# Composing two weight matrices in passes of 264 and 384 columns instead of 392 and 256

## The edit

`RB` goes from 256 to 384 and `RA` from 392 to 264. The first pass then holds the 136 small columns and j tile 0; the second holds j tiles 1, 2 and 3. The loads and casts follow: each of the four chunks of `s1` is 904 instead of 1032 elements per partition, and `m2b` is 384 columns for each chunk instead of 256. The copies and low parts of j tile 1 (`take_j1`, `hi_j1`, `lo_j1`) are now taken out of the second pass's banks, in instructions of their own.

```diff
9.36 2.51 -16,7 +16,7 9.36 2.51
 SM = ER + E
 M2W = SM + D
 JW = D // 2
-RB = JW
+RB = D - P
 RA = M2W - RB
 S1W = D + ER
 NS = S1W // P
9.36 2.51 -75,18 +75,18 9.36 2.51
             return ctx.enter_context(nc.semaphore(name))
 
 
-        s1_w = sb("s1", [P, KC * (S1W + RA)], f32)
-        s1_wh, s1_wl = sb("s1_h", [P, KC * (S1W + RA)], f32r), sb("s1_l", [P, KC * (S1W + RA)], f32r)
-        s1, s1_h, s1_l = [t[:].rearrange("p (k c) -> p k c", k=KC) for t in (s1_w, s1_wh, s1_wl)]
-        xs, xs_h, xs_l = [t[:, 0:4 * 2 * HT].rearrange("p (s k c) -> p s k c", s=4, k=2) for t in (s1_w, s1_wh, s1_wl)]
+        s1_w = sb("s1", [P, 4 * 2 * HT], f32)
+        s1_wh, s1_wl = sb("s1_h", [P, 4 * 2 * HT], f32r), sb("s1_l", [P, 4 * 2 * HT], f32r)
+        s1, s1_h, s1_l = [t[:, 0:KC * (S1W + RA)].rearrange("p (k c) -> p k c", k=KC) for t in (s1_w, s1_wh, s1_wl)]
+        xs, xs_h, xs_l = [t[:].rearrange("p (s k c) -> p s k c", s=4, k=2) for t in (s1_w, s1_wh, s1_wl)]
 
         terms = s1_w[:, 0:8 * HT].rearrange("p (n c) -> p n c", c=HT)
 
         m2b_w = sb("m2b", [P, KC * RB], f32)
         m2b_wh, m2b_wl = sb("m2b_h", [P, KC * RB], f32r), sb("m2b_l", [P, KC * RB], f32r)
         m2b, m2b_h, m2b_l = [t[:].rearrange("p (k c) -> p k c", k=KC) for t in (m2b_w, m2b_wh, m2b_wl)]
-        mj0 = m2b
-        g1_h, g1_l = [t[:].rearrange("p (h c) -> p h c", h=HALVES) for t in (m2b_wh, m2b_wl)]
+        mj0 = m2b_w[:, 0:KC * JW].rearrange("p (k c) -> p k c", k=KC)
+        g1_h, g1_l = [t[:, 0:HALVES * HT].rearrange("p (h c) -> p h c", h=HALVES) for t in (m2b_wh, m2b_wl)]
         g2_h, g2_l = sb("g2_h", [P, HALVES, HT], f32r), sb("g2_l", [P, HALVES, HT], f32r)
         gt_h, gt_l = (g1_h, g2_h), (g1_l, g2_l)
 
9.36 2.51 -144,6 +144,7 9.36 2.51
         a_done, b_done = sem("a_done"), sem("b_done")
         a_hi, a_lo = sem("a_hi"), sem("a_lo")
         m11_out, m21_out, m12_out = sem("m11_out"), sem("m21_out"), sem("m12_out")
+        mj1_out = sem("mj1_out")
         m22_hi, j1_hi, b_free = sem("m22_hi"), sem("j1_hi"), sem("b_free")
         s_sum, s_hi, s_lo = sem("s_sum"), sem("s_hi"), sem("s_lo")
         t_sum, t_hi, t_lo = sem("t_sum"), sem("t_hi"), sem("t_lo")
9.36 2.51 -217,7 +218,14 9.36 2.51
 
             def hi_a(d):
                 act.wait_ge(a_done, d + 1)
-                nc.scalar.copy(cw_h[:, d, SM:], ps[:, d, 0:RA]).then_inc(a_hi, 1)
+                nc.scalar.copy(cw_h[:, d, SM:SM + RA], ps[:, d, 0:RA]).then_inc(a_hi, 1)
+
+            def take_j1(a, b, bank):
+
+                nc.scalar.copy(mj0[:, a:b, P:JW], ps[:, bank:bank + b - a, 0:P]).then_inc(mj1_out, 1)
+
+            def hi_j1(a, b, bank):
+                nc.scalar.copy(cw_h[:, a:b, C0 + P:], ps[:, bank:bank + b - a, 0:P]).then_inc(j1_hi, 1)
 
             def hi_x(h, c):
                 act.wait_ge(in_x[h], 16)
9.36 2.51 -262,7 +270,7 9.36 2.51
             for d in range(2):
                 hi_a(d)
                 act.wait_ge(a_lo, d)
-                nc.scalar.copy(mj0[:, d, :], ps[:, d, SM:RA]).then_inc(m11_out, 1)
+                nc.scalar.copy(mj0[:, d, 0:P], ps[:, d, SM:RA]).then_inc(m11_out, 1)
             for d in range(2, NS):
                 hi_a(d)
             act.wait_ge(in_m1, 16)
9.36 2.51 -270,15 +278,20 9.36 2.51
             hi_x(0, 0)
             hi_x(0, 1)
             act.wait_ge(b_done, 2)
-            nc.scalar.copy(m12[:], ps[:, BANK_B[0]:BANK_B[1] + 1, 0:RB]).then_inc(m12_out, 1)
+            take_j1(0, 2, BANK_B[0])
+            nc.scalar.copy(m12[:], ps[:, BANK_B[0]:BANK_B[1] + 1, P:RB]).then_inc(m12_out, 1)
+            hi_j1(0, 2, BANK_B[0])
             act.wait_ge(a_lo, 4)
-            nc.scalar.copy(mj0[:, 2:4, :], ps[:, 2:4, SM:RA]).then_inc(m21_out, 1)
+            nc.scalar.copy(mj0[:, 2:4, 0:P], ps[:, 2:4, SM:RA]).then_inc(m21_out, 1)
             hi_x(1, 0)
             act.wait_ge(b_done, 4)
-            nc.scalar.copy(zb_h[:, 0:2, :], ps[:, BANK_B[2]:BANK_B[3] + 1, 0:RB]).then_inc(m22_hi, 1)
+            take_j1(2, 4, BANK_B[2])
+            hi_j1(2, 4, BANK_B[2])
+            nc.scalar.copy(zb_h[:, 0:2, :], ps[:, BANK_B[2]:BANK_B[3] + 1, P:RB]).then_inc(m22_hi, 1)
             hi_x(1, 1)
             act.wait_ge(b_done, NS)
-            nc.scalar.copy(zb_h[:, 2, :], ps[:, BANK_B[4], 0:RB]).then_inc(j1_hi, 1)
+            hi_j1(4, 5, BANK_B[4])
+            nc.scalar.copy(zb_h[:, 2, :], ps[:, BANK_B[4], P:RB]).then_inc(m22_hi, 1)
             hi_s(1)
             hi_t(1)
             take_small(0)
9.36 2.51 -341,13 +354,16 9.36 2.51
                 dve.wait_ge(a_hi, d + 1)
                 if d < 2:
                     dve.wait_ge(m11_out, d + 1)
-                lo(cw_l[:, d, SM:], ps[:, d, 0:RA], cw_h[:, d, SM:]).then_inc(a_lo, 1)
+                lo(cw_l[:, d, SM:SM + RA], ps[:, d, 0:RA], cw_h[:, d, SM:SM + RA]).then_inc(a_lo, 1)
 
             def lo_x(h, c):
                 dve.wait_ge(in_x[h], 16)
                 dve.wait_ge(x_hi, 2 * h + c + 1)
                 lo(xt_l[:, h, 2 * c:2 * c + 2, :], xt[:, h, 2 * c:2 * c + 2, :],
                    xt_h[:, h, 2 * c:2 * c + 2, :]).then_inc(x_lo, 1)
+
+            def lo_j1(a, b, bank):
+                lo(cw_l[:, a:b, C0 + P:], ps[:, bank:bank + b - a, 0:P], cw_h[:, a:b, C0 + P:]).then_inc(b_free, 1)
 
             def lo_s(n, m):
                 dve.wait_ge(s_hi, m)
9.36 2.51 -452,22 +468,28 9.36 2.51
             lo_x(0, 1)
             dve.wait_ge(m11_out, 2)
             dve.wait_ge(m12_out, 1)
+            dve.wait_ge(mj1_out, 1)
             minus(mt[:, 0], m12[:], mj0[:, 0:2, :]).then_inc(t_sum, 1)
+            dve.wait_ge(j1_hi, 1)
+            lo_j1(0, 2, BANK_B[0])
             dve.wait_ge(s_sum, 1)
             minus(xs[:, 1], xs[:, 0], xt[:, 0, 0:2, :]).then_inc(s_sum, 1)
-            m22 = ps[:, BANK_B[2]:BANK_B[3] + 1, 0:RB]
+            m22 = ps[:, BANK_B[2]:BANK_B[3] + 1, P:RB]
             dve.wait_ge(m22_hi, 1)
             dve.wait_ge(t_sum, 1)
             minus(mt[:, 1], m22, mt[:, 0]).then_inc(t_sum, 1)
             lo_x(1, 0)
             minus(mt[:, 2], m22, m12[:]).then_inc(t_sum, 1)
-            lo(zb_l[:, 0:2, :], m22, zb_h[:, 0:2, :]).then_inc(b_free, 1)
+            lo(zb_l[:, 0:2, :], m22, zb_h[:, 0:2, :])
+            lo_j1(2, 4, BANK_B[2])
             dve.wait_ge(t_sum, 2)
             dve.wait_ge(m21_out, 1)
+            dve.wait_ge(mj1_out, 2)
             minus(mt[:, 3], mj0[:, 2:4, :], mt[:, 1]).then_inc(t_sum, 1)
             lo_x(1, 1)
-            dve.wait_ge(j1_hi, 1)
-            lo(zb_l[:, 2, :], ps[:, BANK_B[4], 0:RB], zb_h[:, 2, :]).then_inc(b_free, 1)
+            dve.wait_ge(m22_hi, 2)
+            lo(zb_l[:, 2, :], ps[:, BANK_B[4], P:RB], zb_h[:, 2, :])
+            lo_j1(4, 5, BANK_B[4])
             minus(xs[:, 2], xt[:, 0, 0:2, :], xt[:, 1, 0:2, :]).then_inc(s_sum, 1)
             dve.wait_ge(s_sum, 2)
             minus(xs[:, 3], xt[:, 0, 2:4, :], xs[:, 1]).then_inc(s_sum, 1)
9.36 2.51 -654,7 +676,7 9.36 2.51
 
 
             pe.wait_ge(m12_out, 1)
-            pe.wait_ge(b_free, 2)
+            pe.wait_ge(b_free, 3)
             p1(0)
             p5(0)
             p6(0)
```

## What the kernel has to compute

```python
def cond(x, ids, W, Wr, A, B):             # layer 1: 8 experts of rank 16
    base = x @ W.T
    logits = x @ Wr.T + 5.0 * one_hot(ids)
    topw, topi = top_k(logits, 2)
    gates = sum(one_hot(topi) * softmax(topw))
    h = einsum('btd,erd->bter', x, A)
    return base + 2.0 * einsum('bter,bte,eor->bto', h, gates, B)

def ffn(x, W_base, b_base, W_router, A, B): # layer 2: the same form, a bias, gates by its own router
    ...

x = x + ffn(cond(x, ids, ...), ...)         # (8, 128, 512) float32
```

## Where the time went without the edit

| | before |
|---|---|
| median of 3 runs | 74.14 us (73.6 to 74.15) |
| the profiled execution | 73.65 us |
| its span | 71.9 us |
| granted TensorE clock | full (1.0) |
| TensorE matmuls busy | 68.2 us (95%), 399 instructions |
| VectorE busy | 51.1 us (71%), 127 instructions |
| ScalarE busy | 32.8 us (46%), 59 instructions |
| chain that ended last | TensorE 91%, DMA 4%, ScalarE 1% |
| DMA rate in the slices from 5.4 to 14.4 us | 392 to 433 GB/s |

### Its profile

The page is one execution under the profiler, slowest core; times in us unless marked ns, Lnnn a source line. Parts: engine busy times, 40 slices in busy tenths (PEclk is TensorE's granted clock), DMA queues, the critical chain, the costliest instruction groups (busy, mean ns, idle before and its releaser), DMA issues.

```text
span 71.9 us, 1122 instructions
## 1 busy us (share of the span) xinstructions
PE 68.2 (95%) x399; PEld 59.3 (83%) x399; DVE 51.1 (71%) x127; ACT 32.8 (46%) x59; POOL 10.9 (15%) x15
## 2 busy tenths in 40 slices
PE   5989999999999999999999999999999999999950
PEld 2268999999999999999888878977888888888940
DVE  0070779479999999999999864695979342089920
ACT  5254675589989992694545035030033170000050
POOL 4000000000000000000000029950000599200000
PEclk9999999999999999999999999999999999999999
DMA  0999999970000000000000000000000000009875
GB/s 8 301 267 392 399 400 425 433 302 23 0 0 0 0 5 0 0 0 9 0 0 0 0 0 0 0 5 0 0 0 0 0 9 0 0 0 374 324 290 180
DMA packets 3173, 7.45 MB, mean 104 GB/s; under 512 B 608, under 2 KB 992, under 8 KB 2912
## 3 DMA queue, kind: packets, MB, share of 16 engines
q1 hardware_dynamic: 3168, 7.38, 27.4%
HBM read 5.28 MB, written 2.10 MB: 103 GB/s over the span
## 4 chain that ended last, share of the span: by engine, by line
PE 91%; DMA 4%; ACT 1%; issue 0%
PE ps L507 25%; PE ps L509 24%; PE ps L508 24%; PE ps L625 5%; PE ps L629 4%; PE ps L628 4%; DMA s<-in_s 4%; PE ps L595 2%; PE ps L605 2%; ACT s_h L256 1%; PE ps L607 1%; ACT xt L316 1%
## 5 line engine op out<-in xcount | busy, mean ns | idle before, releaser
L196 POOL TENSOR_TENSOR xt<-xt,s 128x512 f32<-128x512 f32 x8 | 10.1, 1291 | 50.1 <-DVE gated L406 50.1
L331 DVE TENSOR_TENSOR s_l<-s,s_h 128x1024 fp32r<-128x1024 f32 (+5 forms) x11 | 10.0, 932 | 3.1 <-ACT s_h L256 3.0
L252 ACT COPY s<-ps 128x512 f32<-128x512 f32 x8 | 4.7, 587 | 15.0 <-PE ps L509 15.0
L507 PE MATMUL ps<-cw,xt_h 128*128 128x272 f32 x32 | 9.3, 289 | 0.0
L508 PE MATMUL ps<-cw,xt_h 128*128 128x272 f32 x32 | 9.2, 288 | 0.0
L509 PE MATMUL ps<-cw,xt_l 128*128 128x272 f32 x32 | 9.2, 287 | 0.0
L421 DVE SCALAR_TENSOR_TENSOR xt<-ps,bias,xt 128x512 f32<-128x512 f32 x7 | 5.0, 748 | 3.4 <-PE ps L509 3.4
L256 ACT CAST s_h<-s 128x256 fp32r<-128x256 f32 (+4 forms) x7 | 4.5, 668 | 4.0 <-DMA s<-in_s 3.9
L508 PEld LDWEIGHTS ps<-cw,xt_h 128*128 128x128 f32 x32 | 6.0, 189 | 0.0
L507 PEld LDWEIGHTS ps<-cw,xt_h 128*128 128x128 f32 x32 | 6.0, 188 | 0.0
L509 PEld LDWEIGHTS ps<-cw,xt_l 128*128 128x128 f32 x32 | 6.0, 188 | 0.0
(11 more groups left out here) (121 smaller groups left out, 170.6 us busy)
## 6 DMA issues: line engine op xcount, KB each, us to landing
xt<-in_xt SPq DMA_DIRECT2D x2, 1024.0 KB, 9.5
out<-xt SPq DMA_DIRECT2D x7, 256.0 KB, 2.0
s<-in_s SPq DMA_DIRECT2D x2, 516.0 KB, 6.0
m2b<-in_m2b SPq DMA_DIRECT2D x1, 512.0 KB, 7.2
s<-in_s SPq DMA_DIRECT2D x1, 324.0 KB, 4.7
m<-in_m SPq DMA_DIRECT2D x1, 272.0 KB, 7.4
s<-in_s SPq DMA_DIRECT2D x1, 260.0 KB, 2.7
s<-in_s SPq DMA_DIRECT2D x1, 256.0 KB, 2.8
```

Source lines behind the costliest of these rows:

```text
L196: nc.gpsimd.tensor_tensor(result[:, h, j, :], result[:, h, j, :], terms[:, n, :], ALU.add).then_inc(x_plus, 1)
L252: nc.scalar.copy(terms[:, n, :], ps[:, bank, :]).then_inc(term_out, 1)
L331: return nc.vector.tensor_tensor(out, whole, hi.bitcast(f32), ALU.subtract)
L507: nc.tensor.matmul(out, lhs[0], rhs[0], start=start, stop=False, skip_group_check=again)
```

## Forecast, written ahead of the run

TensorE was taken to set the end, with its first pass now waiting for input: last chunk ready near 10.9 us plus 12.3 us ends the second pass near 23.2 against 22.40, hence +0.8 us, 74.9 us, range 74.3 to 75.5.

## Timing with the edit

The kernel now needs 2.0% more time.

The changed kernel took 75.44 us (median of 6, 75.03 to 76.34) against 73.77 us (73.53 to 74.15) for the kernel before on the same chip: a ratio of 1.0195, 95% interval 1.0161 to 1.023, so it is slower by about 2%. The ratio leaves out the execution of 76.34 us, which lay over 1.5% above the fastest of the same kernel. The profiled execution took 75.09 us, with a span of 73.3 us where it was 71.9.

The account below looks back on a forecast made before the run.

Parts of the forecast that it names:

- A fed TensorE gains nothing from moving columns: Both passes: 264 columns cost 0.121 us, 384 cost 0.175; per pair the sum stays 0.296 us.
- TensorE now waits in the first pass, in small waits spread over four chunks: First pass: a quarter's 15 matmuls take 1.8 us instead of 2.7, and input doesn't come that fast.
- The time is set by the last chunk: First pass: last chunk lands about 0.6 us earlier, its low part ends near 10.9 (before 11.87), and TensorE waits for it.
- The landing itself: Input loads: 64 KB less in each of four chunks at some 410 GB/s lands the last one near 8.8 us.
- From the last chunk's product to the end of the second pass 12.3 us: From 10.9 us, 15 matmuls of 0.121 and 60 of 0.175 take 12.3 us; second pass ends near 23.2, before 22.40.
- The earlier start is swallowed: Start of first pass: shorter first load and cast start it some 0.2 us earlier, but the waits swallow this.
- Nothing behind the second pass gives it back, and the new copies don't set the end: After the passes: j tile 1's parts add about 1 us to VectorE; gates end at 42.45, TensorE reaches transposes 0.8 after 43.00.
- On the other side: Strongest counter-case, first pass: smaller low parts free VectorE, waits all but vanish, earlier start counts, 73.9 us; no separate chance given.
- The sum: Whole kernel: second pass ends near 23.2 against 22.40 and nothing behind gives it back, hence +0.8 us, 74.9 us.

## Looking back

### Why the prediction was right, and which step was off

The main cause of the slower time: the first pass runs while the input still comes in, and with 264 columns it has too little work per chunk to cover the way of the next one. The matmuls of a chunk take 1.80 us instead of 2.67, but the input doesn't come that much faster, and TensorE's time above its own pace in the first pass grew from 0.58 to 2.42 us, nearly all of it waiting, while the columns taken out of it are paid in full later (the second pass takes 10.49 us instead of 7.06). The wait that set the time was the one for chunk 2: its cast began at 8.01 us (8.21 before), its low part was ready at 10.17, and TensorE started on it at 10.21; from there on it never waited. Without the loads of chunks 2 and 3 the changed kernel fell from 75.44 to 74.40 us and the kernel before stayed (74.20 against 73.85 in the same runs, ratio 1.003 with 1 inside its interval). With TensorE in both kernels held until all high and low parts of the first pass's input were ready, the gap of 1.67 us came down to 0.2 us, once above and once below the kernel before (81.03, or 80.67 with fewer warm-up matmuls, against 80.85).

- **A fed TensorE gains nothing from moving columns: right.** The forecast put 264 columns at 0.121 and 384 at 0.175 us; the traces have 1.80 / 15 = 0.120 and 10.49 / 60 = 0.175. Held back until all input was there, both passes took 17.8 us in the kernel before and 17.8 to 18.0 us in the changed one.
- **TensorE now waits in the first pass, in small waits spread over four chunks: right in kind.** It took 1.39, 0.32 and 0.71 us above pace in chunks 0, 1 and 2. For chunk 3 it did not wait. The forecast also took the kernel before to run without a gap from 4.08 us on; its chunks 0 and 1 already took 0.58 us above pace, which the columns of busy time don't show.
- **The time is set by the last chunk: it lands 0.6 us earlier, and TensorE goes on when its low part ends, near 10.9: this is the step that failed.** The low part of the last chunk ended at 9.06 + 2.25 = 11.31 us, but TensorE wasn't waiting for it. It was held by chunk 2, whose low part was ready at 10.17; the ten low matmuls of chunk 2 ran from 10.21 to 11.52, and only then did TensorE come to the last chunk, 0.21 us after that was ready. Had the last chunk landed as early as forecast, by this trace TensorE would still have come to it at 11.52. In the kernel before, too, the margin at chunk 2's low part (0.29 us) was smaller than the 0.8 us at the last chunk on which the forecast rested. With the casts and low parts of chunks 2 and 3 in two pieces, chunk 2's low matmuls started at 9.48, the last chunk's product at 10.99, and the kernel took 75.00 us instead of 75.44 (0.34 us between the two traces; the intervals of the times overlap).
- **The landing itself** was sized too early as well: the forecast took 64 KB less in each of four chunks at 410 GB/s. The cast of the last chunk began at 9.16 us instead of 9.47, 0.31 us earlier, and that of chunk 2 only 0.20 us earlier.
- **From the last chunk's product to the end of the second pass 12.3 us: right.** From the start of the last chunk's product at 11.52 to the end of the second pass at 23.81 it is 12.29 us. The end was missed by 0.6 us (forecast 23.2) because this stretch began at 11.52 and not at 10.9.
- **The earlier start is swallowed: right.** The first matmul came 0.38 us earlier (0.2 was forecast), and chunk 0 lost 1.39 us against 0.41 by its end.
- **Nothing behind the second pass gives it back, and the new copies don't set the end: right.** The end of the second pass moved by 1.41 us and the span by 1.4. The three low parts of j tile 1 (0.42, 0.41 and 0.28 us) are on VectorE, whose gates end at 42.30 + 1.29 = 43.59 while TensorE reaches the transposes at 44.36.
- **On the other side, the smaller low parts free VectorE and the waits all but vanish, 73.9 us: it didn't happen.** The low part of chunk 2 was what TensorE waited for.
- **The sum: +0.8 forecast, +1.4 in the spans, +1.67 in the medians.** The direction and the cause, a first pass that runs out of input, held; the start of the last chunk's product was put 0.6 us too early. The profiled execution, at 75.09 us, was one of the changed kernel's faster ones. That 75.44 us still lies inside the stated range, just under its end of 75.5, is in part luck: the forecast started from 74.14 us, the median of three executions before, and over six executions the kernel before took 73.77.

Not settled: how much earlier the smaller loads land. In the stretch from 3.70 to 9.16 us the DMA moved 324 GB/s in the trace of the changed kernel and 359 in that of the kernel before. But with TensorE held until the input was ready, the changed kernel had 368 GB/s and the kernel before 369, and the last cast began 0.45 us earlier (8.59 against 9.04), not far from the 0.6 us forecast. And in the held changed kernel with fewer warm-up matmuls it was 334 GB/s, with that cast at 9.60. With one trace of each kernel, a lower rate of the shorter rows (3,616 bytes instead of 4,128) can't be told from the way in which landings move from one execution to the next.

On the rate itself, the Trainium skill ("DMA: Bandwidth & Descriptors", section "Where 436 GB/s comes from") gives 435 GB/s as the ceiling of the sixteen ports into the on-chip memory, and says that for transfers from the chip's main memory a limit of about 358 GB/s for a core binds before it. The trace of the changed kernel comes near the first in a late stretch, with 432 GB/s from 11.52 to 13.32 us, and so is above the second; here the measurement decides. In the first two stretches of the first pass it lies under both, at 306 and 342.

### What to carry to other kernels

When a stage computes on input as it lands, its width is part of the overlap: work taken out of it isn't saved but moved behind the input, where it costs its full price. Before you narrow such a stage, read for every chunk, and for its high and its low part, how long it had been ready when the engine came to it (here 0.29 us at chunk 2's low part, 0.8 us at chunk 3), and compare that with the work taken out ahead of it (0.87 us for each chunk). Here the part with the least margin set the time, and it was not the last to land. And count the way of a chunk from landing to use (cast, low part, first matmul), not its arrival: cutting the cast and the low part of chunks 2 and 3 in two ended the second pass 0.34 us earlier here without one byte less.

### What the runs showed of the hardware

- **The same loads land at different times.** The cast of chunk 3 of the changed kernel began at 9.16 us in one execution, at 8.59 in the gated one, and at 9.60 in the gated one with fewer warm-up matmuls, with the same list of loads (gated: TensorE held until all of this input was cast and its low parts were made).
- **In some executions TensorE ran early matmuls at half pace, with the granted clock shown as 1.00.** In chunk 0 of the changed kernel four matmuls of 264 columns start 0.22 us apart, then the distance falls to 0.12:

```profile
5.38 0.42 PE L650 MATMUL ps<-s_l,s_h 128*128 128x264 f32 x1
5.60 0.42 PE L651 MATMUL ps<-s_h,s_l 128*128 128x264 f32 x1
5.82 0.39 PE L650 MATMUL ps<-s_l,s_h 128*128 128x264 f32 x1
6.04 0.29 PE L651 MATMUL ps<-s_h,s_l 128*128 128x264 f32 x1
6.17 0.28 PE L650 MATMUL ps<-s_l,s_h 128*128 128x264 f32 x1
```

  264 columns in 0.22 us are 1.2 GHz; in 0.12 us they are close to 2.4 GHz. Ahead of them TensorE had run its warm-up matmuls until 3.9 us and then five matmuls of chunk 0 with pauses for their casts. In the kernel before, the low matmuls of chunk 0 already start at the full pace, 0.18 us apart for 392 columns, from 5.30 us. Nor does it belong to the narrower matmuls: with chunks 2 and 3 cast in two pieces, an edit that leaves chunk 0 alone, the same 264-column matmuls start 0.12 us apart from 5.32 us on. What makes the difference isn't shown. The Trainium skill ("TensorE: Matmul & The Clock Gate", section "Back-to-back issue gap") gives for a single matmul in isolation a distance of N / 1.2 GHz cold and N / 2.4 GHz plus 2.5 ns warm, with N the columns, by which 264 columns would take an estimated 0.220 and 0.113 us; the trace agrees with the first and has 0.120 for the second.

  The slow matmuls were about 0.3 us of chunk 0's 1.39. They didn't move the end, since TensorE went on to wait for chunk 2's cast at 9.01, which hung on a landing at 8.01 and not on TensorE.
